# Earlier parameter and zero traffic, first keys split off, the causal mask moved to TensorE, and a two-head maximum

## Chip, cores and metric

The kernel runs on one core of a Trainium2 chip (trn2). The metric is the device time of one execution in microseconds. TensorE is called PE, VectorE DVE, ScalarE ACT, GpSimd POOL and SyncE SP, as in the profile.

## The reference, cut to what matters

Eight sequences of 512 tokens with 128 channels pass through eight stages, each one's output being the next one's input: a gated linear attention ("gla"), a routed feed-forward ("ffn"), a random-feature attention ("favor"), the "ffn" again, a second-order attention ("taylor"), a mixture-of-experts block with causal softmax attention ("moe"), a state-space block ("ssd"), and "moe" again. The part that the change touches most is the attention in front of the experts:

```python
scores = jnp.einsum('bhqd,bhkd->bhqk', q, k) * scale      # 16 heads of 8 channels
causal = jnp.triu(jnp.ones((S, S), bool), k=1)
scores = jnp.where(causal, -jnp.inf, scores)
attn = jax.nn.softmax(scores, axis=-1)
out = jnp.einsum('bhqk,bhkd->bhqd', attn, v)
```

The experts' weights, 3072 KB, are used as a bf16 part and a bf16 rest.

## The kernel before, in words

**Program.** `program` builds the stages one after the other; each ends in a barrier of all engines (`end_stage`). All parameters lie in one DRAM tensor, cut into groups: common 256 KB, gla 1536, ffn 1024, favor 1024, taylor 2304, moe 2816, ssd 768, expert 3072. A first block loads x (2048 KB, L2692), then common and the groups of the first five stages (L2669), and sets constants. Between taylor and the first moe stage stand two blocks of their own. The first only waits for the early groups. In the second, SP loads the expert weights in four chunks (L2739), then moe and ssd, and clears the DRAM rows into which tokens will be scattered (L2745); ACT rounds each chunk to bf16 (L2752) and DVE forms the rest (L2760). The next stage starts when all have left this block.

**InputNorm.** Each stage starts by taking mean and variance of its input rows on DVE: first the four tiles of sequence 0 (`statistics(dve, 0)`, L272 to L294), later the 28 tiles of the others (`statistics(dve, 1)`), each with a guess of the reciprocal root from ACT (L302, L304). In gla the DVE's second statistics stand before the first `log_decay`, and ACT's second guess before its copy of the first projection (L400).

**Attention stage.** 8 sequences (s), 16 heads in 8 pairs (t or p). Each pair is cut in three units (u) by query tiles: 512 columns; 384 and 128; 256. Both heads of a pair stand side by side: partitions 0 and 64 of `stack`, and the two banks of a PSUM pair. For each unit there are two score products, both bf16 with 48 or 50 rows: `query_rows` (L1684), queries on the partitions, only for the maximum of each row; and `key_rows` (L1725), keys on the partitions, with the negated maximum in two further rows, whose exponentials (ACT, L1535) are masked by POOL (L1456) and multiplied with the values (`sums`, L1750).

DVE's `row_max` takes the maximum of each query row (L1332): one pass for each head and query tile, which adds the mask `attn_future` and writes the sum back to PSUM, followed by a read of the accumulator. That is eight passes over 2560 columns for a pair. `split_max` (L1343, L1344) makes two bf16 parts of it for four heads, PE turns them (`turn_max`, L1713), ACT copies them (L1528), and SP sends them into `stack` (`send_max`, L1605, four DMAs of 2 KB).

The queries and keys of the next sequence come by way of DRAM: POOL splits them into three bf16 parts (`split`, L1437 to L1447), SP writes them (`write_parts`, L1597) and loads them back (`load_stack`, L1614, n = 0 for queries, n = 1 for keys, 384 KB a DMA, two DMAs each).

The order on each engine is written out by hand. PE goes through `for s: for t: for u:`, and in each step first does `query_rows` of the pair four ahead (for t = 4 and on that is pair t - 4 of sequence s + 1), then `key_rows(s, t, u)`, then at even t `sums` of the two pairs before, then the side work of that step. There are two buffers of query rows: unit n waits for the maximum of unit n - 2. SP's order within s is: `send_max(s, 1)`, `load_stack(s + 1, 0)`, `write_parts(s + 1, 1)`, `load_stack(s + 1, 1)`, `send_max(s, 2)`, `send_max(s, 3)`, `send_max(s + 1, 0)`, `write_parts(s + 2, 0)`. `query_rows(s + 1, 0, 0)`, at step t = 4, waits until queries and keys have all landed; `key_rows(s, 4, 0)` behind it waits for `send_max(s, 2)`.

## Time and profile before

| | us |
|---|---|
| median of 3 runs | 3353.71 (3352.94 to 3361.32) |
| profiled execution, its own time | 3350.08 |
| its span, first to last instruction | 3348.3 |
| busy in the span: PE, DVE, ACT, POOL | 2619.5, 2239.6, 1543.2, 714.4 |

A row of the timeline gives the start, the length, the engine, the source line, the operation and the tensors; "x4" merges four in a row; what stands in brackets is the idle time before it and what ended it. Rows of PE are matmuls, of PEld weight loads, of SPq the issuing of DMAs. Matmuls are pipelined, so that the lengths of single ones overlap.

### The profile page before, as it was taken

To read this page: it belongs to the slowest core of one execution; us is meant where nothing else is said; L and a number is where in the kernel's file an instruction comes from. 1 tells how busy PE (TensorE), PEld (TensorE's weight loads), DVE (VectorE), ACT (ScalarE), POOL (GpSimd) and SP (SyncE) were. 2 spreads that over 40 slices of the span, in tenths; PEclk is the share of its full clock that TensorE was granted. 3 is DMA by queue.
4 is the path that set the end of the run, shared out by engine and by line. 5 is a ranking of instruction groups with operands and counts; after the bars stand their busy time and mean duration, and the time that the engine had idled before them with its cause. 6 is when DMAs were issued, how large, how long until landed. Compare 5 with 4: busy or idle time off the path is not lost. (4 is left out here: it accounts for less than half of the span.)

```text
span 3348.3 us, 58153 instructions
## 1 busy us (share of the span) xinstructions
PE 2619.5 (78%) x19328; PEld 1539.6 (46%) x19328; DVE 2239.6 (67%) x6894; ACT 1543.2 (46%) x2721; POOL 714.4 (21%) x1092
## 2 busy tenths in 40 slices
PE   6785977786789999992788869957667568887896
PEld 2332655554554444441233347836556423333685
DVE  4345856666766766675788856657777678885664
ACT  2333433332445555551466646634333236665564
POOL 0000000000000000001566547230000046653633
PEclk9897889998799999996799969977677679987898
DMA  2000000000000000006333203210000033330333
GB/s 100 0 0 0 0 0 1 0 0 0 0 0 1 0 0 0 0 1 189 70 76 70 57 15 103 83 49 0 0 0 0 10 75 70 76 77 2 95 90 88
DMA packets 113220, 117.41 MB, mean 35 GB/s; under 512 B 14992, under 2 KB 103056, under 8 KB 109712
## 3 DMA queue, kind: packets, MB, share of 16 engines
q1 hardware_dynamic: 103120, 96.77, 11.3%
q0 software_dynamic: 8192, 16.79, 1.7%
q8 instruction: 97, 1.59, 0.2%
q10 hardware_dynamic: 1728, 1.57, 0.2%
q14 instruction: 83, 0.68, 0.1%
HBM read 60.82 MB, written 53.74 MB: 34 GB/s over the span
## 5 line engine op out<-in xcount | busy, mean ns | idle before, releaser
L1332 DVE CUSTOM_DVE_ANT_0 bank<-bank,late 128x512 f32<-128x512 f32 (+3 forms) x1024 | 472.1, 523 | 109.1 <-PE bank L1684 106.3
L1535 ACT ACTIVATE attn_weights<-bank 128x512 f32<-128x512 f32 (+1 forms) x768 | 363.5, 524 | 187.8 <-PE bank L1725 184.3
L1423 POOL TENSOR_SCALAR attn_xr<-x,attn_outer_mean_var,attn_outer_rstd 128x128 f32<-128x128 f32 x64 | 50.9, 797 | 1561.3 <-DVE attn_outer_rstd L294 1561.3
L1456 POOL TENSOR_SCALAR_AFFINE_SELECT attn_weights<-attn_weights 128x256 f32<-128x256 f32 x512 | 203.1, 410 | 300.3 <-ACT attn_weights L1535 294.9
L1101 ACT ACTIVATE taylor_weights<-bank,consts 128x1024 f32<-128x1024 f32 (+1 forms) x192 | 176.2, 969 | 111.8 <-PE bank L1161 111.8
L1725 PE MATMUL bank<-attn_stack 50*128 50x512 bf16 (+3 forms) x1024 | 185.5, 325 | 52.4 <-ACT attn_weights L1535 42.5
L1750 PE MATMUL bank<-attn_weights,attn_vals 128*32 128x512 f32 (+3 forms) x2048 | 211.1, 513 | 3.1 <-DVE attn_turned L1324 3.1
L1038 DVE SCALAR_TENSOR_TENSOR taylor_weights<-taylor_weights,early 128x1024 f32<-128x1024 f32 (+1 forms) x192 | 191.8, 1040 | 6.3 <-ACT taylor_weights L1101 2.5
L1684 PE MATMUL bank<-attn_stack 48*128 48x512 bf16 (+3 forms) x1024 | 150.4, 330 | 53.2 <-DMA attn_stack<-attn_scratch 26.7
L1051 DVE RECIPROCAL taylor_den<-taylor_den 128x512 f32<-128x512 f32 x32 | 107.3, 3353 | 124.6 <-ACT taylor_den L1107 124.6
L2062 DVE TENSOR_TENSOR moe_prod<-bank,moe_gate 128x384 f32<-128x384 f32 x184 | 102.6, 557 | 128.0 <-ACT moe_gate L2165 124.4
L2127 POOL DMA_INDIRECT moe_picked<-slot_rows_out,moe_slot x128 | 122.4, 956 | 171.2 <-DMA slot_rows_out<-moe_result 131.5
L2255 PE MATMUL bank<-late,moe_prodT 128*128 x1104 | 154.3, 275 | 2.6 <-ACT moe_prodT L2169 2.6
L1169 PE MATMUL bank<-taylor_weights,taylor_vals 128*32 128x512 f32 (+3 forms) x2048 | 151.1, 435 | 0.0
L1332 DVE DVE_READ_ACCUMULATOR2_ANT attn_biggest<- 128x1 f32 x1024 | 144.8, 141 | 0.0
L2255 PEld LDWEIGHTS bank<-late,moe_prodT 128*128 128x128 f32 x1104 | 137.9, 191 | 8.4 <-issue 4.5
L2118 POOL DMA_INDIRECT slot_rows_in<-moe_hr,moe_slot x128 | 124.7, 974 | 59.5 <-issue 43.9
L2169 ACT COPY moe_prodT<-bank 128x384 f32<-128x384 f32 x184 | 88.1, 479 | 101.5 <-PE bank L2264 99.0
L2231 PE MATMUL bank<-expert_parts,moe_parts 128*128 x368 | 121.9, 331 | 2.2 <-ACT moe_parts L2159 1.7
L1684 PEld LDWEIGHTS bank<-attn_stack 48*128 48x128 bf16 x1024 | 45.2, 96 | 169.2 <-issue 63.2
L2232 PE MATMUL bank<-expert_parts,moe_parts 128*128 x368 | 121.2, 329 | 0.0
L2233 PE MATMUL bank<-expert_parts,moe_parts 128*128 x368 | 120.8, 328 | 0.0
(447 smaller groups left out, 5943.5 us busy)
## 6 DMA issues: line engine op xcount, KB each, us to landing
attn_stack<-attn_scratch SPq DMA_DIRECT2D x56, 384.0 KB
moe_xin<-slot_rows_in SPq DMA_DIRECT2D x184, 64.0 KB
slot_rows_out<-moe_result SPq DMA_DIRECT2D x184, 64.0 KB
attn_scratch<-attn_parts SPq DMA_DIRECT2D x60, 192.0 KB
attn_scratch<-attn_parts SPq DMA_DIRECT2D x60, 128.0 KB
attn_stack<-attn_max_rows SPq DMA_DIRECT2D x256, 2.0 KB
slot_rows_in<-zero SPq DMA_DIRECT2D x2, 1984.0 KB, 20.1
attn_scratch<-attn_parts SPq DMA_DIRECT2D x60, 64.0 KB
```

The source lines that it names most:

```text
L1038: nc.vector.scalar_tensor_tensor(part(n, side, b), part(n, side, b), 0.5, causal(b), ALU.add, ALU.mult).then_inc(weight_ready, 1)
L1101: nc.scalar.activation(part(n, side, b), k.psum[:, 2 * side:2 * side + 2, 0:USED[b]], ACT.Square, bias=k.const(4.0 / 32.0 ** 0.5), scale=C ...
L1169: last = mm(bank[32 * g:32 * g + 32, j * P:512], stationary(j, n * GROUP + g), weights[:, n % 2, g, FLAT[b] + c:FLAT[b] + c + 512 - j * P] ...
L1332: last = nc.vector.tensor_tensor_reduce(rows[:, e, c:c + n], rows[:, e, c:c + n], w("attn_future")[:, 512 - n:512], -1.0, 3e38, ALU.add, A ...
L1456: last = nc.gpsimd.affine_select(own, own, [[0, 2], [1, P]], ALU.is_ge, 0.0, base=0, channel_multiplier=-1)
L1535: nc.scalar.activation(weights[:, p % SLOTS, e, FLAT[u]:FLAT[u] + USED[u]], p_score[:, e, 0:USED[u]], ACT.Exp, scale=SCALE).then_inc(weigh ...
L1684: last = mm(rows[:, e, c:c + (i + 1) * P], stack[own, b, 0, p, i * P:(i + 1) * P], stack[own, b, 1, p, 0:(i + 1) * P], start=True, stop=True)
L1725: last = mm(p_score[:, e, c:c + 512 - j * P], stack[own, b, 1, p, j * P:(j + 1) * P], stack[own, b, 0, p, j * P:512], start=True, stop=True)
L1750: last = mm(p_sum[32 * c:32 * c + 32, j * P:512], vals[:, j * HEADS + h, (1 - e_of_rows) * VW:(3 - e_of_rows) * VW], weights[:, (2 * m + c ...
L2118: nc.gpsimd.indirect_dma_start(out=rows_in[part][:, :], out_offset=at, in_=hr[:, row, :], in_offset=None).then_inc(sent[part], 16)
L2127: nc.gpsimd.indirect_dma_start(out=picked[:, n, row % PLACES, :], out_offset=None, in_=rows_out[part][:, :], in_offset=at).then_inc(fetche ...
L2255: ins = mm(p_down[:, 0:P], prodT[:, i % 2, m * P:(m + 1) * P], w("moe_wd")[:, bass.ds(owners[i] + m * P, P)], start=(m == 0), stop=(m == H ...
```

## The change

- **Parameters.** x is loaded in two parts, sequence 0 first and the other seven after common and gla. The other groups and the expert weights are loaded by SP within the gla stage. DVE takes sequence 0's statistics before it waits for the gla parameters; ACT likewise.
- **Clearing and splitting.** The DRAM rows are cleared by SP, and the experts' weights split by POOL in 12 runs of 512 columns, within the first ffn stage. The two blocks between taylor and moe are gone.
- **First keys.** The keys of the next sequence are loaded as two loads of their own: pairs 0 and 1 (`first_keys`), then the other six. `query_rows` waits at pair 0 for all queries and the first keys, and at pair 2 for the rest.
- **Mask by TensorE.** Ahead of the score products of a unit, `query_rows` writes the mask of each diagonal tile into PSUM by a bf16 matmul of 128 columns (weights `future`, 128 x 128, moving `ident`), two for each query tile; the scores are accumulated on it. `future` is set once a stage by a copy on DVE.
- **Maxima.** `row_max` is one `tensor_reduce` for both heads of a query tile, negated, with no mask and no write back: four for a pair instead of eight.

```diff
+                @block.sync                               # in ffn_stage, if n_stage == 1
+                def _(sp):
+                    sp.wait_ge(k.zero_set, 1)
+                    for rows in k.slot_rows[0]:
+                        sp.dma_start(rows.rearrange("(t p) d -> p t d", p=P),
+                                     k.zero[:, :].unsqueeze(1).broadcast_to([P, rows.shape[0] // P, P])).then_inc(k.slots_cleared, 16)
+                @block.gpsimd
+                def _(pool):
+                    pool.wait_ge(k.expert_loaded, 16)
+                    for n, run in enumerate(runs):
+                        nc.gpsimd.tensor_copy(high[:, run], k.expert_whole[:, run]).then_inc(k.expert_high, 1)
+                        pool.wait_ge(k.expert_high, n + 1)
+                        nc.gpsimd.tensor_tensor(low[:, run], k.expert_whole[:, run], high[:, run], ALU.subtract).then_inc(k.expert_low, 1)
...
                     for i, c in BY_QUERIES[u]:
-                        n = (i + 1) * P
-                        for e in range(2):
-                            last = nc.vector.tensor_tensor_reduce(rows[:, e, c:c + n], rows[:, e, c:c + n], w("attn_future")[:, 512 - n:512], -1.0, 3e38,
-                                                                  ALU.add, ALU.min, biggest[:, i, 2 * p + e:2 * p + e + 1])
+                        last = nc.vector.tensor_reduce(biggest[:, i, 2 * p:2 * p + 2], rows[:, :, c:c + (i + 1) * P], AX, ALU.max, negate=True)
...
                     if front(s + 1):
-                        load_stack(s + 1, 0, 0, PAIRS, stack_ready[(s + 1) % 2])
+                        load_stack(s + 1, 0, 0, PAIRS, stack_ready[0][(s + 1) % 2])
                         write_parts(s + 1, 1)
-                        load_stack(s + 1, 1, 0, PAIRS, stack_ready[(s + 1) % 2])
+                        load_stack(s + 1, 1, 0, FIRST_PAIRS, first_keys[(s + 1) % 2])
+                        load_stack(s + 1, 1, FIRST_PAIRS, PAIRS, stack_ready[1][(s + 1) % 2])
...
                     for i, c in BY_QUERIES[u]:
                         for e in range(2):
+                            first = c == 0
+                            mm(rows[:, e, c + i * P:c + (i + 1) * P], future[:, :], ident[:, :], start=first, stop=first, skip_group_check=not first)
+                    for i, c in BY_QUERIES[u]:
+                        for e in range(2):
                             own = slice(64 * e, 64 * e + ROWS)
                             last = mm(rows[:, e, c:c + (i + 1) * P], stack[own, b, 0, p, i * P:(i + 1) * P], stack[own, b, 1, p, 0:(i + 1) * P],
-                                      start=True, stop=True)
+                                      start=False, stop=True, skip_group_check=True)
...
+                sp.dma_start(k.x[:, 0:TILES, :], x_tiles[:, 0:TILES, :]).then_inc(k.x_loaded[0], 16)
+                for g in FIRST_LOADED:                     # common, gla
+                    load(sp, g)
+                sp.dma_start(k.x[:, TILES:, :], x_tiles[:, TILES:, :]).then_inc(k.x_loaded[1], 16)
```

## Rows read from the trace of the kernel before

**Rows 1.** The page, busy time of each engine over the span
```profile
PE 2619.5 (78%) x19328; PEld 1539.6 (46%) x19328; DVE 2239.6 (67%) x6894; ACT 1543.2 (46%) x2721; POOL 714.4 (21%) x1092
```

**Rows 2.** Windows: stretch, length, busy PE, PEld, DVE, ACT, POOL, granted clock, DMA share, GB/s
```profile
1520.00:1554.00 34.00, 0.33 (x3) 0.14 (x2) 8.04 (x7) 5.89 (x4) 0.00 (x0) 0.58 0.95 330
1785.00:1827.00 42.00, 34.86 (x306) 13.69 (x308) 35.04 (x142) 26.52 (x56) 26.52 (x48) 0.96 0.33 77
```

**Rows 3.** Timeline between taylor and the first attention stage
```profile
1520.37 0.69 DVE L1064 TENSOR_TENSOR x<-x,bank 128x512 f32<-128x512 f32 x1 [2.60 <-PE bank L1189]
...
1525.89 28.00 SPq L2745 DMA_DIRECT2D slot_rows_in<-zero  x3
1554.40 0.23 DVE L1315 CAST attn_ident<-resident 128x128 bf16<-128x128 f32 x1 [18.86 <-PEq L2734]
```

**Rows 4.** Timeline at an ordinary change of stage, attention to experts
```profile
1961.43 0.69 DVE L1360 TENSOR_TENSOR h<-h,bank 128x512 f32<-128x512 f32 x1 [2.58 <-PE bank L1778]
1963.13 1.28 ACT L2133 ACT_TABLE_LOAD   x1 [2.95 <-PEq L2630]
```

**Rows 5.** Timeline at the start
```profile
15.12 0.87 DVE L272 BATCH_NORM_STATS2 gla_outer_stats<-x 128x6 f32<-128x128 f32 x4 [14.00 <-DMA early<-w_dram]
...
19.11 5.51 DVE L272 BATCH_NORM_STATS2 gla_outer_stats<-x 128x6 f32<-128x128 f32 x28
```

**Rows 6.** Timeline of DVE, the maxima of one pair before the loop
```profile
1603.21 0.73 DVE L1332 CUSTOM_DVE_ANT_0 bank<-bank,late 128x512 f32<-128x512 f32 x1
...
1606.80 0.14 DVE L1332 DVE_READ_ACCUMULATOR2_ANT attn_biggest<- 128x1 f32 x1
```

**Rows 7.** Timeline in taylor: long passes of DVE, full-height weights on PE
```profile
1504.06 2.36 DVE L1038 SCALAR_TENSOR_TENSOR taylor_weights<-taylor_weights,early 128x1024 f32<-128x1024 f32 x2
...
1516.94 3.39 PE L1189 MATMUL bank<-early,taylor_y 128*128 128x128 f32 x28
```

**Rows 8.** Timeline of PE in sequence 4, four bf16 matmuls of 128 columns
```profile
1788.92 0.39 PE L1713 MATMUL bank<-attn_ident,attn_big_parts 128*8 128x128 bf16 x4 [0.45 <-DVE attn_big_parts L1344]
```

**Rows 9.** Waits from 1620 to 1990: who for whom, total us, times, longest
```profile
DVE bank L1332 <- PE bank L1684: 49.9, 70, 2.3
PEld bank L1725 <- ACT attn_weights L1535: 48.1, 92, 1.2
...
PEld bank L1713 <- DVE attn_big_parts L1344: 17.2, 24, 1.4
...
PEld bank L1684 <- DVE attn_biggest L1332: 16.2, 32, 1.2
```

**Rows 10.** Timeline of SP and PE around step t = 4, sequence 4
```profile
1791.17 2.13 SPq L1605 DMA_DIRECT2D attn_stack<-attn_max_rows  x4
...
1801.80 1.94 SPq L1614 DMA_DIRECT2D attn_stack<-attn_scratch  x2
...
1808.29 0.39 PE L1684 MATMUL bank<-attn_stack 48*128 48x512 bf16 x2 [2.32 <-DMA attn_stack<-attn_scratch]
1809.01 0.61 PE L1725 MATMUL bank<-attn_stack 50*128 50x512 bf16 x2 [0.33 <-DMA attn_stack<-attn_max_rows]
```

**Rows 11.** The tile attn_stack, whole span: who waited for its DMAs
```profile
  PEld bank L1684: 30.2, 13
...
  PEld bank L1725: 6.9, 13
```

**Rows 12.** Timeline in sequence 4: POOL and DVE side by side
```profile
1787.35 1.28 POOL L1437 TENSOR_TENSOR attn_qk<-attn_qk,attn_turned 128x512 f32<-128x512 f32 x1
...
1787.61 1.05 DVE L1343 CAST attn_big_parts<-attn_biggest 128x16 bf16<-128x16 f32 x1
```

**Rows 13.** Groups by form from 1620 to 1900: busy us, mean ns
```profile
L1443 POOL TENSOR_TENSOR attn_qk<-attn_qk,attn_parts 128x512 f32<-128x512 f32 x12 | 13.9, 1162 | 0.0
...
L1343 DVE CAST attn_big_parts<-attn_biggest 128x16 bf16<-128x16 f32 x26 | 10.9, 419 | 0.3
...
L1441 POOL CAST attn_parts<-attn_qk 128x512 bf16<-128x512 f32 x12 | 7.3, 609 | 0.0
```

More of the change, by code:

```diff
@@ L149 @@
 SPLIT = "expert"
+FIRST_LOADED = "common", "gla"
 RUN = 512
@@ L1314, in _ @@
                 k.await_parameters(dve, "moe")
+                nc.vector.tensor_copy(future[:, :], w("attn_future_keys"))
                 nc.vector.tensor_copy(ident[:, :], w("ident")).then_inc(set_up, 1)
@@ L2646, in program @@
         k.banks = [k.psum[:, n, :] for n in range(8)]
-        x_loaded = ctx.enter_context(nc.semaphore("x_loaded"))
+        k.x_loaded = [ctx.enter_context(nc.semaphore(f"x_loaded{n}")) for n in range(2)]
         loaded = {g: ctx.enter_context(nc.semaphore(g + "_loaded")) for g in groups}
@@ L2676, in program, with load_later_parameters @@
         k.w = w
+        def load_later_parameters(sp):
+            for g in groups:
+                if g not in FIRST_LOADED + (SPLIT,):
+                    load(sp, g)
+            a, z = groups[SPLIT]
+            sp.dma_start(k.expert_whole[:, :].rearrange("p (r c) -> p r c", c=RUN),
+                         w_dram[:, a:z].rearrange("p (r c) -> p r c", c=RUN)).then_inc(k.expert_loaded, 16)
+        k.load_later_parameters = load_later_parameters
         k.await_parameters = await_parameters
@@ L2685, in program @@
         hold(resident, [g for g in groups if g not in EARLY + LATE + (SPLIT,)])
-        early = ExitStack()
+        hold(ctx.enter_context(nc.sbuf_tensor("late", [P, width_of(LATE)], F32)), LATE)
+        k.slot_rows = [[nc.dram_tensor(f"slot_rows_{n}{part}", (tiles * P, P), F32, kind="Internal").ap() for part, tiles in enumerate(PART_TILES)]
+                       for n in ("in", "out")]
+        k.slots_sent = [ctx.enter_context(nc.semaphore(f"slots_sent{n}", num=216 + n)) for n in range(len(PART_ROWS))]
+        k.slots_fetched = [ctx.enter_context(nc.semaphore(f"slots_fetched{n}", num=222 + n)) for n in range(16)]
+        k.slot_uses = 0
+        k.slots_cleared = ctx.enter_context(nc.semaphore("slots_cleared", num=238))
+        k.zero = ctx.enter_context(nc.sbuf_tensor("zero", [P, P], F32))
+        k.zero_set = ctx.enter_context(nc.semaphore("zero_set", num=239))
+        wide = width_of([SPLIT])
+        k.expert_parts = ctx.enter_context(nc.sbuf_tensor("expert_parts", [P, 2, wide], BF16))
+        k.expert_loaded = loaded[SPLIT]
+        k.expert_high, k.expert_low = (ctx.enter_context(nc.semaphore(n)) for n in ("expert_high", "expert_low"))
+        early, splitting = ExitStack(), ExitStack()
         hold(early.enter_context(nc.sbuf_tensor("early", [P, width_of(EARLY)], F32)), EARLY)
+        k.expert_whole = splitting.enter_context(nc.sbuf_tensor("expert_whole", [P, wide], F32))
         with nc.Block() as block:
@@ L2707, in program @@
             k.end_stage()
-        with nc.Block() as block:
-            @block.sync
-            def _(sp):
-                for g in EARLY:
-                    sp.wait_ge(loaded[g], 16)
-        early.close()
-        hold(ctx.enter_context(nc.sbuf_tensor("late", [P, width_of(LATE)], F32)), LATE)
-        wide = width_of([SPLIT])
-        k.slot_rows = [[nc.dram_tensor(f"slot_rows_{n}{part}", (tiles * P, P), F32, kind="Internal").ap() for part, tiles in enumerate(PART_TILES)]
-                       for n in ("in", "out")]
```

85 lines of the change are left out of this document (31 added, 54 removed).

## The prediction

> **What bounds the kernel now.** I began with the page. PE is the busiest engine with 78% of the span, DVE has 67%, ACT 46% [rows 1]; no engine is full, so the answer differs from stage to stage and I went on stage by stage, through windows and the timeline.
>
> One stretch stands out. Between taylor and the first attention stage, 34 us, PE works 0.33 us and DVE 8.04, while the DMA engines are 95% busy [rows 2]. The reader should follow this in the timeline [rows 3]: the last result of taylor is there at 1520.37 + 0.69 = 1521.06; SP then spends 28.00 us on issuing the DMAs that clear the DRAM rows, to 1553.9; DVE starts at 1554.40. Nothing of this is part of the chain from layer to layer.
>
> The other place is the attention stage, twice in the program, some 400 us each. In a settled sequence of 42 us PE is busy 34.86 us and DVE 35.04, at a granted clock of 0.96, so mostly at 2.4 GHz [rows 2]. The waits show that neither leads alone [rows 9]: DVE waited 49.9 us for query rows, PE 48.1 us for the exponentials, 17.2 us for the split maxima and 16.2 us for the maxima that free a buffer. And once a sequence PE stands before `query_rows(s + 1, 0, 0)` for the DMA of the keys [rows 10]: 13 times, 30.2 us in all [rows 11].
>
> **The change, part by part.** The sum is made against the profiled execution, 3350.1 us of its own time (span 3348.3); the median of the runs, 3353.7, lies 3.6 above it, which I add at the end.
>
> *The gap between taylor and moe.* An ordinary change of stage takes 1963.13 - (1961.43 + 0.69) = 1.0 us [rows 4]. Attention now starts 1554.40 - 1521.06 = 33.3 us after taylor's last result [rows 3]. Left over: 33.3 - 1.0 = 32.3, I take 32. The bounds are narrow, 30 to 33, since the work leaves the stretch altogether. **-32.**
>
> *What moves into ffn.* SP's 28 us of issuing there lie beside a stage of some 230 us that issues no DMA of its own: 0. POOL's split is 12 runs of a cast (0.609 us) and a subtraction (1.162 us) [rows 13], with two hand-overs of about 0.07, so 12 x 1.9 = 23 us, on an engine that is otherwise free. But it disturbs DVE: a cast of 16 columns started at 1787.61 beside a POOL subtraction or addition and ended at 1788.66, with it [rows 12]; that form takes 0.419 us on average in the loop [rows 13]. DVE's ffn work is a chain of short operations. If some 20 of those in the 23 us are each 0.2 us late, the cost is 4 us. Below it is bounded by nothing (other forms are not held), above by 12 runs x 1.05 = 13 us, if each holds DVE once for as long as that cast. **+4.** The Trainium skill (GPSIMD Engine Reference, Specifications) says that GpSimd shares its SBUF interfaces with VectorE, with contention for VectorE's operations of two SBUF inputs or in its two-port modes; the row agrees for the cast. By that page most of ffn's DVE operations are exposed, the cost would lie near the upper bound, and the sum would be some 9 us smaller.
>
> *The start.* DVE begins at 15.12, when x (2048 KB), common (256) and gla (1536) have landed, 3840 KB [rows 5]. After: x of sequence 0, common and gla are 2048 KB, so the first chain starts several us earlier. But the second statistics need the rest of x, and with it the same 3840 KB, so they can't start before about 15.1; they started at 19.11. Behind them wait ACT's second guess and, in ACT's order (L302, L304, then L400), the first projection's copy, and with it the whole first sequence. So the gain is 19.1 - 15.1 = 4, not the 5 to 6 that the first chain wins. Bounds 2 (if the rest of x is slower behind the others) and 6. **-4.**
>
> *Maxima before the loop.* Each attention stage takes the maxima of four pairs before its loop, with DVE without a gap. One pair takes 1606.80 - 1603.21 = 3.59 us for eight passes over 2560 columns [rows 6]. A pass of 1024 columns takes 2.36 / 2 = 1.18 [rows 7]. From 3.59 = 2560 r + 8 f and 1.18 = 1024 r + f follow r = 1.04 ns a column and f = 0.12 us a pass. Four passes then cost 2.66 + 0.47 = 3.12 us: 0.47 less a pair. No row shows a `tensor_reduce`; its bounds are 2.66 us (no fixed part) and 3.59 (nothing gained, should each carry twice the fixed part). I take 3.12, the same engine, width and type. 2 stages x 4 pairs x 0.47 = 3.8, less two casts of `future` at 0.23 [rows 3]. **-3.3.**
>
> *Within the loop: mask against maxima.* PE gets eight matmuls of 128 columns a pair. Four bf16 matmuls of 128 columns take 0.39 us [rows 8], of which about 0.2 is the pipeline's end: 0.06 each. But their weights have 8 columns. With 128 x 128 weights, in f32, 28 take 3.39 us, 0.12 each [rows 7]. I take 0.06, since bf16 and the number of columns agree, and keep 0.12: 0.48 us a pair, at most 0.97. DVE loses 0.47 a pair. So the loop exchanges 0.48 on PE for 0.47 on DVE, 60 pairs in each stage, 29 us against 28 us. What comes out depends on who waits. PE's part is hidden where PE would stand anyway, before the exponentials (92 of 192 units, 48.1 us) and before the DMA; DVE's part is worth something only where PE waits for DVE, 17.2 + 16.2 us and some 12 us at the rotary products, 46 in all [rows 9]. I take a third of PE's 29 as hidden behind ACT (10), a quarter behind the DMA (7), and a quarter of the 46 as won (12): 29 - 29 = 0 for each stage. As a check I moved the starts of five pairs of sequence 4, 1816 to 1836. Through three pairs PE falls 0.39 behind, less than 3 x 0.48, since twice it only waits less for a rotary product; at 1828 the exponentials carry these 0.38 on; then comes `turn_max`, which stood 0.45 before the split maxima (as at 1788.92 in [rows 8]), behind a cast that POOL held for 1.05 us [rows 12]. With maxima 0.47 earlier the cast slips in ahead of POOL, PE wins its 0.39 back, and at 1836 it is 0.1 early. **0**, with bounds of ±12 for both stages from the shares. Where PE runs at the lower clock, the mask costs double.
>
> *First keys.* PE's stall of 2.32 us before the keys looks like the gain, at 13 places. But look at the row behind it [rows 10]: `key_rows(s, 4, 0)` then waits until 1809.01 for `send_max(s, 2)`, whose DMAs SP issues behind both key loads, from 1801.80 + 1.94 = 1803.7. Four take 2.1 us, as the row at 1791.17 shows, so they are out by 1805.9, and yet they land 0.7 us behind the 768 KB of keys, in 13 of 14 sequences [rows 11]. The change leaves them behind the same 768 KB and adds two issues (1.94 us for two here, 0.8 elsewhere). So the stall moves from `query_rows` to `key_rows` and ends at the same 1809. What is late next is the maximum rows. **0**, between -0.3 x 14 = -4 (the query rows' place) and +0.8 x 14 = +11 (two more issues in front).
>
> Sum: -32 + 4 - 4 - 3.3 + 0 + 0 = -35.3. Profile 3350.1 - 35.3 = 3314.8; with the 3.6 of the median, 3318.
>
> **The rivals.**
> - *The keys pay.* The maximum rows land by their own issue, early, and each of the 14 sequences wins the stall: 30.2 us [rows 11]. For it: they are small, and only their place binds them. Against: the 13 waits right behind. Time 3318 - 30 = 3288.
> - *Attention is DVE's.* PE has room for the mask, and 46 us of waits for DVE in each stage shrink by half: 3318 - 46 = 3272. For it: DVE's share equals PE's. Against: DVE waits for PE more (49.9) than PE for DVE.
> - *Weights come between.* Full-height mask weights can't be loaded beside matmuls on half the rows, and each costs something between. At 0.08 us, 0.02 x 8 x 120 pairs = 19 us: 3337. The Trainium skill (TensorE: Matmul & The Clock Gate, Back-to-back issue gap) gives about 81 ns for a matmul of 128 columns in a stream of weight loads and matmuls, against 56 alone. By that page the masks would be 0.65 us a pair.
> - *Slower: the mask at 0.12 us.* Then PE gets 0.97 a pair, and the further 0.48 x 120 = 58 us find no pause left, as those are used up: 3318 + 58 = 3376. It decides from about 0.11 us a mask, where the whole gap is eaten. For it: [rows 7] is the only one with full weights. Against: it is f32. A reduce at half DVE's rate (2.66 us more a pair) would do the same and worse.
>
> **How the numbers follow.** A measurement of this kernel tells 0.3%, 10 us, from no change. My forecast, 3318, has 0.58 (its own range 3303 to 3332, from the bounds of ffn, start, loop and keys taken together); the keys 0.11; DVE's 0.07; weights at 0.08 us 0.10; a mask cost between 0.09 and 0.11, ending within 10 us of before, 0.05; the mask at 0.12, or a slow reduce, 0.09. Faster: 0.58 + 0.11 + 0.07 + 0.10 = 0.86; same 0.05; slower 0.09. The range takes in keys and 0.08 us masks and leaves out the DVE case and the two last (0.21): 3285 to 3345.
>
> **What the profile after would show.** Between L1064 and the first instruction of attention 1 us instead of 33. The 28 tiles' statistics start at about 15. A pair of maxima takes 3.1 us before the loop. Masks in a row start 0.06 apart. PE no longer waits before `query_rows` at t = 4 for attn_scratch, but 2 to 3 us before `key_rows` for attn_max_rows, 14 times. PE waits less for split maxima. In ffn, DVE operations in 23 us are longer. Wrong would be: a loop whose 42 us change by more than 1, a stall at the keys that is gone with nothing in its place, or ffn longer by over 10 us.

## The result, and the profile after

The changed kernel takes 3335.27 us, median of 6 runs (3332.95 to 3343.35), beside 3357.52 of the kernel before (6 runs, 3351.02 to 3365.53): a ratio of 0.9935, 95% interval 0.9916 to 0.9954. So it is faster, by some 22 us; the forecast was 35. Its profiled execution took 3336.61 us, span 3334.8, which is 13.5 less than the profiled one of before, where the forecast's sum had 35.3.

A first reading goes by position: the start of each stage's first statistics, in both executions.

| start of | before | after | after less before |
|---|---|---|---|
| ffn, first | 310.4 | 309.6 | -0.8 |
| favor | 456.5 | 464.1 | +7.6 |
| taylor | 985.6 | 993.3 | +7.7 |
| attention, first | 1554.4 | 1529.7 | -24.7 |
| ssd | 2232.7 | 2216.6 | -16.1 |
| attention, second | 2653.0 | 2637.1 | -15.9 |
| end of the span | 3348.3 | 3334.8 | -13.5 |

The differences from line to line give the terms: the first ffn stage costs 8.4 and the gap gives 32.4. The attention stages alone, each from its first instruction on DVE to the first statistics of the experts, cost 8.1 (408.8 to 416.9) and 2.9 (416.0 to 418.9). Each term is then looked up in the timeline.

**The gap.** After taylor's last result (compare [rows 3]) the DVE block of attention starts 1529.58 - 1528.58 = 1.0 us later:
```profile
1527.89 0.69 DVE L1091 TENSOR_TENSOR x<-x,bank 128x512 f32<-128x512 f32 x1 [2.60 <-PE bank L1216]
...
1529.58 0.23 DVE L1343 CAST attn_future<-late 128x128 bf16<-128x128 f32 x1 [0.82 <-PEq L2667]
```

**The first ffn stage.** Timeline around its first statistics, with POOL's split beside it:
```profile
309.61 0.87 DVE L273 BATCH_NORM_STATS2 ffn_outer_stats<-x 128x6 f32<-128x128 f32 x4
...
312.62 1.15 POOL L556 TENSOR_TENSOR expert_parts<-expert_whole,expert_parts 128x512 bf16<-128x512 f32 x1
312.68 1.11 DVE L179 SCALAR_TENSOR_TENSOR ffn_outer_tmp<-ffn_outer_var,ffn_outer_guess 128x4 f32<-128x4 f32 x1 [0.67 <-ACT ffn_outer_guess L305]
...
315.50 0.61 POOL L554 CAST expert_parts<-expert_whole 128x512 bf16<-128x512 f32 x1
315.61 0.52 DVE L290 TENSOR_TENSOR ffn_outer_var<-ffn_outer_var,ffn_outer_rstd 128x4 f32<-128x4 f32 x1
316.16 0.16 DVE L291 TENSOR_TENSOR ffn_outer_var<-ffn_outer_var,ffn_outer_rstd 128x4 f32<-128x4 f32 x1
...
319.73 3.60 DVE L311 TENSOR_SCALAR ffn_yn<-x,ffn_outer_mean_var,ffn_outer_rstd 128x128 f32<-128x128 f32 x4
```
An operation on four columns lasts 1.11 us, from just behind the start of POOL's subtraction to just behind its end. Another (L290) lasts 0.52 in the same way beside POOL's cast; the next one (L291), which begins in the short pause between two instructions of POOL, takes its usual 0.16. The statistics (0.87) are not held. From the first statistics to the first scaling it is 10.1 us; before, 315.40 - 310.42 = 5.0. The four scalings take 3.60 instead of 1.11.

**The start.** The timeline of DVE; compare [rows 5]:
```profile
4.02 0.87 DVE L273 BATCH_NORM_STATS2 gla_outer_stats<-x 128x6 f32<-128x128 f32 x4 [2.85 <-PEq L2751]
...
11.54 1.11 DVE L311 TENSOR_SCALAR gla_xn<-x,gla_outer_mean_var,gla_outer_rstd 128x128 f32<-128x128 f32 x4 [4.59 <-DMA early<-w_dram]
17.23 5.51 DVE L273 BATCH_NORM_STATS2 gla_outer_stats<-x 128x6 f32<-128x128 f32 x28 [4.58 <-DMA x<-x_dram]
```
The second statistics do wait for the rest of x, as the forecast had it, but until 17.23 and not 15.1: 1.9 us are won. Of these only 0.8 are left where ffn begins (309.6 against 310.4), and in the nine other profiled kernels below whose gla stage has the same code ffn begins between 309.6 and 312.1. So no gain of the start is shown beyond the gla stage.

**The maxima before the loop.** A pair takes 3.0 us and two take 6.13, against 3.59 a pair in [rows 6]:
```profile
1575.30 6.13 DVE L1359 TENSOR_REDUCE attn_biggest<-bank 128x2 f32<-128x1024 f32 x8
1582.67 3.00 DVE L1359 TENSOR_REDUCE attn_biggest<-bank 128x2 f32<-128x1024 f32 x4
```

**The loop at step t = 4.** SP and PE in one sequence; compare [rows 10]:
```profile
1783.13 1.70 SPq L1642 DMA_DIRECT2D attn_stack<-attn_scratch  x4
...
1784.88 10.78 SPq L1633 DMA_DIRECT2D attn_stack<-attn_max_rows  x8
...
1786.62 0.39 PE L1721 MATMUL bank<-attn_stack 48*128 48x512 bf16 x2
...
1790.13 0.60 PE L1762 MATMUL bank<-attn_stack 50*128 50x512 bf16 x2 [3.12 <-DMA attn_stack<-attn_max_rows]
```
The query rows (L1721) no longer wait, and the key rows right behind them wait 3.12 us for the maximum rows. Over the whole span, those who waited for the DMAs of `attn_stack`, against [rows 11]:
```profile
  PEld bank L1762: 41.5, 14
```
14 times, as forecast, but 41.5 us in all, where 37.1 were lost before (30.2 + 6.9).

**The loop as a whole.** Windows of 280 us, each from 11 us behind the first key product of the loop (1615.2 before, 1589.3 after); the columns are as in [rows 2]. First before, then after:
```profile
1626.00:1906.00 280.00, 238.06 (x2017) 91.05 (x2010) 234.89 (x939) 178.61 (x369) 175.98 (x319) 0.92 0.33 75
```
```profile
1600.00:1880.00 280.00, 254.67 (x2338) 111.40 (x2330) 195.69 (x305) 172.17 (x355) 171.25 (x309) 0.95 0.32 74
```
DVE lost 39 us of work and PE gained 17. ACT, whose work over a whole loop is the same (217 to 218 us), is a gauge of progress: 178.6 and 172.2, so the loop advances 3.6% more slowly. And the granted clock rose from 0.92 to 0.95.

### The profile page after: what moved, and what is told of

It reads as the page before. It is cut to its first block and busy times, and to the rows that moved or that the text cites. A ratio compares the mean times of both kernels' runs of the same rounds, so it can differ in the third digit from the quotient of the medians.

```text
span 3334.8 us, 58709 instructions
## 1 busy us (share of the span) xinstructions
PE 2678.3 (80%) x20352; PEld 1595.4 (48%) x20352; DVE 2163.4 (65%) x5356; ACT 1537.4 (46%) x2717; POOL 733.6 (22%) x1116
## 5 line engine op out<-in xcount | busy, mean ns | idle before, releaser
L1359 DVE TENSOR_REDUCE attn_biggest<-bank 128x2 f32<-128x1024 f32 (+3 forms) x512 | 401.6, 818 | 200.1 <-PE bank L1721 196.9
L1762 PE MATMUL bank<-attn_stack 50*128 50x512 bf16 (+3 forms) x1024 | 176.4, 313 | 58.8 <-DMA attn_stack<-attn_max_rows 37.2
L1787 PE MATMUL bank<-attn_weights,attn_vals 128*32 128x512 f32 (+3 forms) x2048 | 198.3, 486 | 1.6
L1078 DVE RECIPROCAL taylor_den<-taylor_den 128x512 f32<-128x512 f32 x32 | 107.3, 3353 | 124.5 <-ACT taylor_den L1134 124.5
L1721 PE MATMUL bank<-attn_stack 48*128 48x512 bf16 (+3 forms) x1024 | 143.1, 319 | 0.0
L2155 POOL DMA_INDIRECT slot_rows_in<-moe_hr,moe_slot x128 | 123.7, 966 | 59.6 <-issue 44.2
L1717 PE MATMUL bank<-attn_ident,attn_future 128*128 128x128 bf16 x1024 | 128.6, 231 | 8.3 <-DVE attn_biggest L1359 8.3
L1717 PEld LDWEIGHTS bank<-attn_ident,attn_future 128*128 128x128 bf16 x1024 | 72.0, 101 | 111.0 <-issue 76.1
```

The lines of the kernel that those rows point to most:

```text
L1359: last = nc.vector.tensor_reduce(biggest[:, i, 2 * p:2 * p + 2], rows[:, :, c:c + (i + 1) * P], AX, ALU.max, negate=True)
L1717: mm(rows[:, e, c + i * P:c + (i + 1) * P], future[:, :], ident[:, :], start=first, stop=first, skip_group_check=not first)
L1762: last = mm(p_score[:, e, c:c + 512 - j * P], stack[own, b, 1, p, j * P:(j + 1) * P], stack[own, b, 0, p, j * P:512], start=True, stop=True)
L1787: last = mm(p_sum[32 * c:32 * c + 32, j * P:512], vals[:, j * HEADS + h, (1 - e_of_rows) * VW:(3 - e_of_rows) * VW], weights[:, (2 * m + c ...
```

## The experiments

All ratios are to the kernel before on the same chip. The kernels ran on two chips, on which the kernel before took 3351 to 3353 us (e1 to e5, e10 to e12) and 3349 (e6 to e9), so where two of them are compared the ratios say as much as the medians. "Loop" is the time from the first to the last instruction of `key_rows`' line, in the first and in the second attention stage; before it is 337.5 and 344.8, after 346.8 and 350.0.

**e1, the first keys undone.**
```diff
-                        load_stack(s + 1, 1, 0, FIRST_PAIRS, first_keys[(s + 1) % 2])
-                        load_stack(s + 1, 1, FIRST_PAIRS, PAIRS, stack_ready[1][(s + 1) % 2])
+                        load_stack(s + 1, 1, 0, PAIRS, stack_ready[1][(s + 1) % 2])
```


> All of the change but the split of the key load: two DMAs again for all eight pairs' keys. Theory (the stall only moved): PE waits before query_rows at t = 4 for attn_scratch again, about 30 us in all, and 7 us for attn_max_rows, against 41 us for attn_max_rows alone in the changed kernel; the attention loops change by -5 to 0 us each, the time is 3325 to 3335. Rival (the first keys bring something that other parts of the change hide): the loops get 5 us or more longer each, 3345 or more.


Measured: 3335.9 us, ratio 0.9949 (0.9932 to 0.9965), against 0.9935 with the keys split. The intervals overlap: the first keys are worth nothing that can be told, as forecast. The time lies just above the 3325 to 3335 that were expected, but the loops move by more than the 5 us allowed them: they are 353.7 and 340.2, one 7 longer and one 10 shorter than after. The stall stands before the masks now, in front of the query rows, and the profile names nothing that ended it ("issue"):
```profile
1795.35 0.37 PE L1711 MATMUL bank<-attn_ident,attn_future 128*128 128x128 bf16 x2 [4.14 <-issue]
```
In the first stage PE's matmuls stand 20.2 us at this place in six pauses, where in after they stand 18.4 before the maximum rows in seven.

**e2, the old maxima; e3, the reduction without the mask.** e2 takes back both the mask and the reduction. e3 keeps the reduction and drops the mask, so that its maxima and scores take in future keys of the diagonal tile.
```diff
-                    for i, c in BY_QUERIES[u]:
-                        for e in range(2):
-                            first = c == 0
-                            mm(rows[:, e, c + i * P:c + (i + 1) * P], future[:, :], ident[:, :], start=first, stop=first, skip_group_check=not first)
```


> All of the change but mask and maxima: row_max and query_rows as before. Theory (PE sets the pace in the loop, and the mask is paid in full while DVE's saving is only more waiting of DVE): the first loop goes from 346.8 us back to 338 to 342, the second from 350.0 to 345 to 348, the stretch before each gets 1 to 2 us longer, the time is 3322 to 3330. Rival (the loops got longer by the key DMAs): loops unchanged, time 3335 to 3340.

> All of the change but the mask matmuls: the maxima are taken over the whole tiles, future keys of the diagonal tile included, so the mask is left out of the maxima (not of the weights). It prices the mask. Theory: the mask costs PE 0.055 us each behind a full-height matmul and 0.11 or more behind a half-height one, so 0.6 to 0.9 us a pair; without it each loop is 10 to 18 us shorter than 346.8 and 350.0, but not shorter than 330, and DVE's waits for PE stay far above the 50 us of before; time 3305 to 3317. Rival (masks fall into pauses): each loop within 4 us of 346.8 and 350.0, time 3330 or more.


Measured: e2 3318.5, ratio 0.989 (0.9869 to 0.9912), loops 332.6 and 341.5. e3 3299.69, ratio 0.9834 (0.9817 to 0.985), loops 330.8 and 334.1. Both came out faster than their theories had it (3322 to 3330, 3305 to 3317). Mask and reduction together made the kernel slower by 17 us (3335 - 3318.5; by the ratios 15). The reduction alone wins 19, the mask beside it costs 36.

So what does a mask take of PE? The two timelines answer where no wait lies between. First after, then e3:
```profile
1782.93 0.38 PE L1762 MATMUL bank<-attn_stack 50*128 50x512 bf16 x2
...
1783.25 0.40 PE L1717 MATMUL bank<-attn_ident,attn_future 128*128 128x128 bf16 x4
...
1783.58 0.39 PE L1721 MATMUL bank<-attn_stack 48*128 48x384 bf16 x4
...
1795.88 0.66 PE L240 MATMUL bank<-resident,attn_xr 128*128 128x128 f32 x4
...
1796.37 0.28 PE L1717 MATMUL bank<-attn_ident,attn_future 128*128 128x128 bf16 x2
...
1796.58 0.28 PE L1721 MATMUL bank<-attn_stack 48*128 48x256 bf16 x2
```
```profile
1772.39 0.38 PE L1757 MATMUL bank<-attn_stack 50*128 50x512 bf16 x2
1772.62 0.38 PE L1716 MATMUL bank<-attn_stack 48*128 48x384 bf16 x4
...
1783.10 0.66 PE L240 MATMUL bank<-resident,attn_xr 128*128 128x128 f32 x4
1783.69 0.28 PE L1716 MATMUL bank<-attn_stack 48*128 48x256 bf16 x2
```
From a half-height key product to the query rows it is 0.65 us with four masks between and 0.23 without, so 0.105 a mask; from a full-height transposition 0.70 with two and 0.59 without, 0.055 a mask. In the same way, behind the 128 x 32 weights of the values two masks add 0.22, behind the 128 x 8 weights four add 0.33, and behind the key products of 256 columns two add 0.32. Counted with how often each occurs between 1640 and 1880 us, 340 masks take 30.8 us: 0.091 each, 0.73 a pair, 43 us a loop. The forecast had 29. Within a group of two or four the masks start 0.055 apart; what they cost beyond that comes once a group, where the weights change.

**e4, the masks beside the old passes.** The old passes mask by themselves; TensorE's mask comes on top.


> The changed kernel with the old maxima (one add-and-min pass a head with its own mask on DVE) kept beside TensorE's mask: the masks alone, in the order where the maximum rows queue behind the keys. The counterpart with neither ran at 3318.5. Theory A (in this order the masks cost all they last, 0.45 us a pair, since PE's pause for the maximum rows makes a cycle of its own and gives nothing back): 3318.5 + 0.45 x 120 less a quarter hidden, about 3355 to 3365. Theory B (the masks cost what they cost beside the reduction, 36 us by the runs with and without): about 3350 to 3355. Rival C (the masks were dear only because DVE's reduction let PE run ahead into the pause; beside the old passes PE waits for DVE anyway, 46 us, and the masks fit in): below 3330.


Measured: 3323.22, ratio 0.9906 (0.9889 to 0.9923), loops 345.5 and 333.6. Both theories fail: beside the old passes the masks cost 5 us, not 32 to 46, a size that rival C gives. The loops disagree, +12.9 in the first against e2 and -7.9 in the second, in which PE hardly stands before the maximum rows any more (4.3 us instead of 11.0). The balance below explains both.

**e5, the maximum rows ahead of the rest of the keys.**
```diff
                         load_stack(s + 1, 1, 0, FIRST_PAIRS, first_keys[(s + 1) % 2])
-                        load_stack(s + 1, 1, FIRST_PAIRS, PAIRS, stack_ready[1][(s + 1) % 2])
-                    for m in range(2, QUADS):
-                        send_max(s, m)
+                        send_max(s, 2)
+                        load_stack(s + 1, 1, FIRST_PAIRS, PAIRS, stack_ready[1][(s + 1) % 2])
+                    else:
+                        send_max(s, 2)
+                    send_max(s, 3)
```


> The changed kernel with one move in SP's order: send_max(s, 2) right behind the first keys, ahead of the load of the other six pairs' keys. Theory (the maximum rows land late because they are queued behind the rest of the keys): the wait of PE for attn_max_rows, 41 us in 14 places, falls below 10 us, each loop gets 10 to 18 us shorter, time 3300 to 3318. Rival 1 (they are late by SP's issuing or by the first keys' own landing): the wait falls by less than a third, time above 3327. Rival 2 (what is late next is the rest of the keys at t = 6): PE waits there for attn_scratch for as long as it won.


Measured: 3283.92, ratio 0.9786 (0.977 to 0.9802), loops 323.0 and 319.5. That is 51 us less than after, more than the 41.5 of the waits, and far below the 3300 to 3318 of the theory: the cause was expected rightly, its price too low. SP in the same place:
```profile
1769.02 0.77 SPq L1642 DMA_DIRECT2D attn_stack<-attn_scratch  x2
1769.84 2.15 SPq L1633 DMA_DIRECT2D attn_stack<-attn_max_rows  x4
...
1772.09 0.81 SPq L1642 DMA_DIRECT2D attn_stack<-attn_scratch  x2
```
Six times in both stages PE still waits for the maximum rows, 2.5 us in all. The small DMAs were late because they stood in one queue behind 576 KB of keys. The Trainium skill (DMA: Bandwidth & Descriptors, Queues, rings and completion order) says that a DMA engine takes the descriptors of a ring in order; the runs agree: the same DMAs, issued ahead, hold PE for hardly anything, though the two issues that now follow them take only 0.8 us of SP. The windows of e5:
```profile
1600.00:1880.00 280.00, 269.90 (x2547) 118.85 (x2546) 212.16 (x330) 188.25 (x387) 180.40 (x329) 0.98 0.33 75
```
ACT got through 188 us of work where it had 172, PE is busy for 270 of 280, and its clock stands at 0.98.

**e6, the same with the old maxima; e7, the same with the reduction and no mask.** e7's edit to the computation is that of e3.


> Both edits at once: the maximum rows of quad 2 are sent ahead of the rest of the keys, and the maxima are taken as in the kernel before, with no mask by TensorE. Theory A (the masks cost PE some 15 us a loop more than the reduction saves, whatever the queue does): against the run with the changed maxima and the early maximum rows (3283.9) this wins again what undoing the maxima won alone, 17 us, so about 3267; loops of about 309 us. Rival B (the two are not additive: with the stall gone, PE has pauses of other kinds that hide the masks, or the old maxima show their length behind the free PE): within 6 us of 3284. Rival C (with the old maxima DVE is late enough that the early maximum rows win less): 3290 to 3300, slower than 3284.

> The mask is left out of the maxima altogether (they are taken over keys of the future too in the diagonal tile), by one reduction for both heads; the maximum rows of quad 2 go ahead of the rest of the keys. It prices the masks and the reduction with no stall in between. Theory A: the masks cost what they cost with the stall, some 36 us for both stages, so about 3284 - 36 = 3248; the reduction against the old passes wins 10 to 20 us beside the run with the old maxima. Rival B (part of the masks' price with the stall was the stall's own, landing later because the queue was later): the masks cost only their own 0.5 us a pair less what is hidden, 15 us for both stages, 3269.


Measured: e6 3282.91, ratio 0.9813 (0.9798 to 0.9828), loops 322.5 and 317.4; e7 3283.41, ratio 0.9807 (0.9793 to 0.9821), loops 323.6 and 320.3. By their medians both came out at e5's time, and theory A misses by 16 and by 35 us; rival B of e7 (3269) misses by 14, rival B of e6 holds. By the ratios, measured on two chips, e5 is even 7 to 9 us the faster. So without the stall the exchange of mask against passes costs nothing, and neither do the masks beside the reduction. The windows of e7 show with what they are paid:
```profile
1600.00:1880.00 280.00, 253.40 (x2112) 98.01 (x2112) 207.34 (x329) 187.71 (x387) 180.09 (x330) 0.90 0.32 75
```
ACT's work is that of e5, 188 us. PE's busy time is 16.5 us less, and its granted clock is 0.90 instead of 0.98 of 2.4 GHz. In the waits of e7 from 1620 to 1900, the second column is what PE's weight loads stood before the exponentials:
```profile
PEld bank L1759 <- ACT attn_weights L1560: 39.6, 74, 1.2
```
and the same group in e5:
```profile
PEld bank L1764 <- ACT attn_weights L1561: 23.6, 61, 0.7
```
So 16 us of the masks lie in PE's pauses before the exponentials, and much of the rest comes back through the clock: the product with the values takes 517 ns on average in e7 and 459 in e5 from 1600 to 1880, the same instruction.

**e10, every mask twice, on e5.**
```diff
                             mm(rows[:, e, c + i * P:c + (i + 1) * P], future[:, :], ident[:, :], start=first, stop=first, skip_group_check=not first)
+                            mm(rows[:, e, c + i * P:c + (i + 1) * P], future[:, :], ident[:, :], start=False, stop=False, skip_group_check=True)
```


> The maximum rows ahead of the rest of the keys, and each mask matmul done twice (-2e30 instead of -1e30 for a key of the future). With and without the first mask this order takes the same time, 3284 and 3283. Theory A (the first masks were paid by PE's pauses and by the granted clock, which stood at 0.98 with them and at 0.90 without; there is nothing left to give): the second ones cost what they last, 0.44 us a pair, 53 us in all, about 3330 to 3340. Rival B (the loop is bound by something that is not PE, the ring of exponentials or SP's queue, and PE's work is free up to there): at most 15 us more, below 3300.


Measured: 3306.27, ratio 0.9857 (0.984 to 0.9873), loops 329.4 and 331.2. The second masks cost 22 us: less than the 53 that they last, more than rival B's 15. Window of e10:
```profile
1600.00:1880.00 280.00, 276.08 (x2912) 137.76 (x2904) 205.79 (x321) 183.02 (x376) 177.21 (x324) 1.00 0.33 76
```
PE's idle time fell from 10.1 to 3.9 us of 280, and the clock had 0.02 to give. Both reserves are used up here, and PE bounds the loop. The second masks start 0.055 us behind the first, 26 us a loop; 7 of idle time and 6 of clock leave 13, and the first loop got longer by 6.4. In the second, 8 and 3 leave 15, and it got longer by 11.7. The rests of 7 and 3 us are not explained.

**e11, the masks beside the old passes, on e5.**


> The maximum rows ahead of the rest of the keys, and the masks by TensorE beside the old passes of the maxima. Its counterpart without masks ran at 3282.9, with a granted clock of 0.93 in the loop. Theory A (where PE doesn't stand before the maximum rows, masks are paid by its pauses before the exponentials and by a higher clock): 3280 to 3292, clock in the loop 0.97 to 0.98. Rival B (masks are free only beside the shorter reduction, since beside the old passes PE's later query rows make DVE later, and DVE is 87% busy there): 3300 or more.


Measured: 3304.4, ratio 0.9856 (0.9838 to 0.9873), loops 328.3 and 330.3, clock in the window 0.98. Rival B: 21 us more than e6 without the masks by the medians, 14 by the ratios and 19 by the loops, though the clock rose from 0.93 and PE waited less for the exponentials (37.7 to 20.2 us from 1620 to 1900). So a higher clock doesn't have to pay for all.

**The balance of the mask.** With the eight kernels side by side (median us), no row is a sum of two effects:

| | old passes | old passes + mask | reduction | reduction + mask |
|---|---|---|---|---|
| maximum rows behind the keys | e2 3318.5 | e4 3323.2 | e3 3299.7 | after 3335.3 |
| maximum rows ahead | e6 3282.9 | e11 3304.4 | e7 3283.4 | e5 3283.9 |

But each mask can be accounted for. What the masks add to a loop should be their time, less what PE waits less for other engines and DMAs (the waits of PE's matmuls, summed over the waits view of that stage), less what the clock gives back (PE's busy share of the window times the loop times the relative rise of the granted clock: for e7 to e5 253.4 / 280 x 323.6 x (1 - 0.90 / 0.98) = 23.9):

| without to with mask, first; second loop | measured | waits | clock | so 480 masks | one |
|---|---|---|---|---|---|
| e3 to after | +16.0; +15.9 | -12.8; -16.2 | -12.2; -15.4 | 41; 48 | 0.085; 0.099 |
| e2 to e4 | +12.9; -7.9 | -21.9; -33.2 | -11.6; -18.1 | 46; 43 | 0.097; 0.090 |
| e7 to e5 | -0.6; -0.8 | -23.0; -24.0 | -23.9; -23.3 | 46; 47 | 0.096; 0.097 |
| e6 to e11 | +5.8; +12.9 | -24.3; -26.9 | -14.5; -8.5 | 45; 48 | 0.093; 0.101 |

From eight loops that differ by -8 to +16 us comes nearly the same price, 0.085 to 0.101 us a mask, and the timelines gave 0.091 by another way. The mask has one cost, some 41 to 48 us a loop. What differs is how much of it PE's pauses and the clock take over: 25 to 32 of it in after, 47 in e5.

Moving the maximum rows is worth 16 to 51 us in the four columns, by the ratios 9 to 50.

What raises the clock is less clear than that it rises. PE's busy share alone doesn't order the runs. Over the whole first loop it is the same in these three, with quite different clocks: first e7, then e4, then after.
```profile
1590.40:1914.00 323.60, 291.57 (x2388) 113.01 (x2386) 227.44 (x363) 217.38 (x450) 197.86 (x370) 0.88 0.29 68
1591.30:1936.80 345.50, 312.37 (x2866) 134.35 (x2862) 268.87 (x1083) 217.97 (x450) 198.11 (x370) 0.95 0.28 64
1589.30:1936.10 346.80, 314.89 (x2865) 136.80 (x2861) 231.96 (x363) 217.81 (x450) 197.54 (x369) 0.94 0.28 63
```
PE is busy for 90 to 91% in all three. In the loops with masks the clock is 0.92 to 0.99, in those without 0.88 to 0.93. No run separates the masks' own work from how full they make PE.

**e8, the split in the gla stage.** The POOL block is moved from ffn into the first stage; the clearing DMAs stay in ffn.


> The changed kernel with POOL's split moved from the ffn stage into the first stage, gla, behind the load of the expert weights. Theory A (POOL's copies and subtractions hold DVE's short operations; the price depends on whether DVE leads where they lie): ffn's first prologue is back at 5.0 us from outer statistics to yn, the start of favor relative to that of ffn is 8 us shorter, and gla, where PE is the busier engine and DVE has pauses, gets 2 to 5 us longer: about 5 us faster in all, 3330. Rival B (ffn's first 8 us come from something else, the DMAs that clear the rows or the block itself): ffn stays as long as in the changed kernel. Rival C (gla's DVE is as exposed as ffn's): ffn 8 us shorter, gla 8 us or more longer, no change in all.


Measured: 3321.52 (6 runs), ratio 0.9921 (0.9909 to 0.9933). The two intervals overlap with those of after, so it is read by position: favor starts 453.7 - 307.6 = 146.1 us behind ffn, as before the change (456.5 - 310.4 = 146.1) and 8.4 less than after. gla did not get longer: ffn starts at 307.6 instead of 309.6. The scalings in gla beside the split, and then the same in after without it:
```profile
48.30 3.41 DVE L311 TENSOR_SCALAR gla_xn<-x,gla_outer_mean_var,gla_outer_rstd 128x128 f32 x4
```
```profile
48.23 1.11 DVE L311 TENSOR_SCALAR gla_xn<-x,gla_outer_mean_var,gla_outer_rstd 128x128 f32 x4
```
They are held there as well, by 2.3 us, but PE takes them up only at 54.39, where it did in after as well (54.37). The window of e8 where ffn begins:
```profile
302.00:326.00 24.00, 8.33 (x28) 5.94 (x28) 16.37 (x105) 6.93 (x18) 0.00 (x0) 0.57 0.92 252
```
The clearing DMAs occupy the DMA engines there by 92%, and DVE gets through 105 instructions; in after it was 41. So the clearing costs nothing, and all of the 8.4 us is POOL's split.

**e9, the later parameters behind the rest of x.**
```diff
+                sp.wait_ge(k.x_loaded[1], 16)
                 k.load_later_parameters(sp)
```


> The changed kernel with one wait more: SP issues the later parameters only when the rest of x has landed. Theory A (at the start the rest of x lands late since the later groups share the DMA engines with it): the wait for the rest of x ends 1.5 to 2.5 us earlier, at about 15.1 instead of 17.2, and all that follows is 2 us earlier. Rival B (the rest of x is bound by its own transfer, and the later groups, issued behind it, take nothing from it): the wait ends where it ended, within 0.3 us, and nothing moves. In either case 2 us is less than the measurement of the whole time can tell, and it is read from the profile.


Measured: 3334.08, ratio 0.9961 (0.9948 to 0.9974). The second statistics start at 17.04 instead of 17.23, as rival B has it. The later groups take next to nothing from the rest of x.

**e12, both mends.** e5 with the split in gla.


> The changed kernel with both mends: the maximum rows ahead of the rest of the keys, and the split in the gla stage. If the two are independent, 3283.9 less the 10.4 us by which favor started earlier with the split in gla: 3273 to 3275, 2.3% faster than the kernel before. If the earlier attention hits something else: 3280 or more.


Measured: 3274.47 (5 runs, 3272.8 to 3281.07), ratio 0.9767 (0.9751 to 0.9783), the fastest of all, 1.7% less than the changed kernel. The median is where independence puts it. By the ratios it is 6 us faster than e5, by the medians 9. In the profiled execution, at 3281.07 the slowest of the five, the first ffn stage is 6.8 us shorter than in e5, and favor and the second ffn stage together are 7 us longer (536.2 against 529.2). Of these 5.4 lie in the second ffn stage (149.2 against 143.8), at a granted clock of 0.84 instead of 0.88. A second execution took 3281.05; the cause was not tried.

## Why the prediction was right, and where not

The time lies in the range, and the side was right; the forecast was 17 us too low, more than the 10 us that a measurement tells. By its own steps, on the profiled executions:

| term | forecast | after | |
|---|---|---|---|
| gap | -32 | -32.4 | the stretch is gone, 1.0 us is left |
| split in ffn | +4 | +8.4 | mis-sized, within 0 to 13 |
| start | -4 | -1.9 | mis-sized, a little below its bound of 2; -0.8 is left at ffn |
| maxima before the loops | -3.3 | -3.5 | from stage prologues of 60.8, 60.8 to 59.6, 58.5 us |
| the two loops | 0 | +14.5 | 337.5 to 346.8, 344.8 to 350.0; outside ±12 |
| sum | -35.3 | -15 | measured -13.5 |

The loops' +14.5 is of one execution each. In e8 and e9, whose attention code is that of after, the two loops together are 7.4 and 3.6 us longer than before, inside ±12. So the size of this miss is 4 to 15 us.

That the range held is luck in part. In after the higher clock beside the masks gave back 12 and 15 us in the two loops, by the balance above, and the forecast had no such term. Without it the time would have been some 3363 (an estimate, 3335 + 28), outside the range and no faster than before.

- *The gap, the maxima.* Right in mechanism and size. r = 1.04 ns a column and f = 0.12 us a pass, worked out from [rows 6, 7], gave 3.12 us a pair, and 3.00 to 3.07 came out, for an operation that no row had shown.
- *The split.* I spread one cast held for 1.05 us [rows 12] over 20 operations at 0.2 us. In fact each operation with two tensors of input, each copy of four columns and nearly each scaling that began under a subtraction or a cast of POOL was held to its end, once or twice every 1.8 us. The upper bound counted the subtractions alone. The chain is serial, so every hold counts. 8.4 lies between the forecast and its upper bound of 13, and e8 shows that such holds cost nothing where DVE has pauses. The rule of the Trainium skill that I weighed against the row (GPSIMD Engine Reference, Specifications) put the cost near the upper bound.
- *The start.* The bound from before (3840 KB by 15.1 us) was taken over as the rest of x's landing. Split in two, the same bytes landed 2 us later, and e9 excludes the later groups as the cause. What it is otherwise was not tried.
- *First keys.* The mechanism is the forecast's: the stall moved one instruction on, to the maximum rows, and e5 shows that their place in SP's queue was the cause. The rival "the keys pay" fails: the maximum rows bound. What I missed was the price of that stall. I counted the stall as 30 us and it was worth 51: in after PE's key products stood 37 us before the maximum rows, and without that the granted clock is 0.98 instead of 0.95, which by the balance of the mask is some 10 us a loop.
- *The loop.* The step that failed is "I take 0.06, since bf16 and the number of columns agree". A mask takes 0.09, since most of them (224 of the 340) come in groups behind products whose weights don't fill all rows or columns; like masks in a row do start 0.055 apart. That is 14 us a loop more than the forecast's 29, and 2 x 14 is more than the 17 us missed. The forecast's 17 a loop for cover was near the truth in size (12.8 and 16.2 in after), but not in place: PE's waits for the exponentials fell by 15.5 and 16.5 us, while its stall before the maximum rows grew from 11.0 to 18.4 and from 13.4 to 18.8. DVE's saving was worth 1.8 and 7.4 us (e2 to e3, no more than equal loops differ by) and not 12; most of it went into DVE's own wait for PE, 106.3 us before and 196.9 after. Not in the forecast at all was the clock, which gave back 12 and 15 us. The first loop grew by 1.2 us a sequence (9.3 over eight), past the 1 us that the forecast had named as a sign of being wrong; the second grew by 0.65.

The rival "weights come between", 0.08 us a mask, comes nearest to what happened; I gave it 0.10. That its time of 3337 was met is luck: at 0.09 a mask its own working gives some 3347; the clock, which it didn't count, took off more than the split and the start added. Its mechanism is shown in part. The masks behind half-height products cost 0.105 to 0.16, twice or more those behind full-height 128 x 128 weights, but behind the values' weights, full in height and 32 columns wide, they cost 0.11 too. I let a row of 8-column weights [rows 8] speak for 128-column ones. The figure that stood beside it, about 81 ns or, as an estimate from it, 0.65 us a pair (the Trainium skill, TensorE: Matmul & The Clock Gate, Back-to-back issue gap), is nearer than my 0.06: 0.091 and 0.73 were measured. The rival "slower" says that the whole gap is eaten at 0.11 us a mask; by its own working that is at 0.06 + 35.3 / 960 = 0.097, and 0.11 is where the kernel would be 10 us slower than before. "Attention is DVE's" is refuted by e6, whose long passes are as fast as e5 and e7.

The stall does not hide PE's work since, as one round of each trace has it, it belongs to a cycle. In after, PE leaves one stall at 1745.06; the parts of the next queries are written from 1767.04; from there SP and the DMAs take 23.1 us to the end of the next stall at 1790.13. The first piece is 22.0 us. In e3, without masks, the two are 19.3 us (1694.64 to 1713.96) and 21.9 (to 1735.89). So PE's work in the first piece, masks with it, lengthens the cycle. The forecast's check on five pairs, 1816 to 1836 us, ended ahead of the point where the cycle closes.

What stays open: why the cover in PE's waits differs as it does, what makes the clock rise, and what the rests in e10 are. Identical loops also differ: in after, e8 and e9, whose attention code is the same, the first took 346.8, 346.8, 343.3 us and the second 350.0, 342.9, 342.6. By that, differences of up to 7 us between two kernels' loops say nothing.

## What to carry to other kernels

When a stall has moved to the next instruction, ask in what queue that instruction's data stands, and move the small transfer that is needed first ahead of the large one: this was worth twice what the whole change brought. Price an instruction by a row with its own neighbours, not by a stream of its like; and where the granted clock differs between two runs, count what it gives back before calling work free or dear. Put POOL's background work into a stage where DVE has pauses, not beside a serial chain of short operations.

## What the runs showed of the hardware

- POOL's subtraction of 128x512 holds DVE's operations with two tensors of input in SBUF, and a copy of four columns, until it ends: 1.11 us instead of 0.16 for four columns. POOL's cast of 128x512 does the same (0.52 instead of 0.16). Statistics (0.87 us for four) are not held; of the scalings of 128 columns most are (3.60 instead of 1.11 us for four). No operation on four columns with one input began under either, apart from the copy. POOL's own subtractions keep their 1.15 us.
- A bf16 matmul of 128 x 128 weights and 128 columns, put between others, took 0.055 us each behind full-height 128 x 128 weights, 0.08 behind 128 x 8, 0.11 behind 128 x 32 and 0.105 to 0.16 behind 50 x 128.
- TensorE's granted clock in the loop was 0.92 at 238 us busy of 280 (before), 0.90 at 253 (e7), 0.97 at 252 (e4), 0.98 at 270 (e5) and 1.00 at 276 (e10); it was higher with the masks than without, also at the same busy time. At the same progress of the loop, e5's masks and 16.5 us more of busy time cost nothing beside e7.
- A `tensor_reduce` for the maximum of 2 x 512 f32 columns in PSUM takes 1.22 us, at the rate of the other passes.
